# A graph network on one core: the normed rows laid into the edge sums' tile ahead of the sums, and the sums moved from layer two's second pass to the passages of layers three and four

## The chip, the cores and the metric

One core of one Trainium2 chip. The core has five engines: TensorE (PE, with PEld for its weight loads), VectorE (DVE), ScalarE (ACT), GpSimd (POOL) and SyncE (SP), and 16 DMA engines. The metric is device microseconds (us) of one launch.

## What the kernel computes

The reference is a two-layer graph network with 6250 nodes of 256 features and 100000 edges. Cut to what matters here, its second layer is:

```python
xn = _layernorm(x)
agg = xn.at[dst].add(xn[src])                  # second edge sums
gnn = (deg_isqrt[:, None] * agg) @ weight
mix = x_mix                                    # of xn, four times:
#   h = layernorm(x_mix)
#   x_mix += softmax(q) @ (softmax_over_nodes(k)^T @ v) @ Wo + bo
#   x_mix += gelu(layernorm(x_mix) @ W1 + b1) @ W2 + b2
x = x + gnn + mix
x = x + top2_of_6_experts(layernorm(x))
```

`agg` is the node's own normed row plus the sum of the normed rows of the nodes that have an edge to it. It needs nothing of the four mixing layers, so it can be summed at any time before `gnn`, beside them.

## The kernel before, in words

The nodes are cut into 50 tiles of T = 125 rows, and two times two tiles (two slots of two tiles) make a body of a pass; a pass has NP = 13 bodies, of which the last has one slot. The five engines run programs of their own, each written out in order, and meet at semaphores; no scheduler moves anything.

The program's order is: a sort of the edges for the first layer, the first layer (A0, B0, C0), then for each of the four mixing layers n = 0 to 3 a first pass `A1.n` and a second pass `B1.n`, then `C1` (the product with the gnn weight, and the routing), then the experts. `A1.n` makes q, k and v and keeps the running context of the softmax over nodes. Since the context needs all nodes, there is a **passage** between `A1.n` and `B1.n`, the function `make_context`, which is a chain across three engines: DVE norms the context (`KR` L1690, `GN` L1693), PE transposes it (L2543), ACT copies it out, PE multiplies it (L2549), DVE masks it (`CNTA`, L1697), PE multiplies it with Wo (L2555), ACT copies it to `MM`, and DVE clears the running context (L1700, L1701), which is the step "cleared". Then body 0 of `B1.n` begins: attention (L2412), the residual and a layernorm on DVE, a transpose (L2403), and the two products of the feed-forward network. Its body ends with a bias add on DVE, L2128.

The second edge sums are cut into 110 **turns** of 8 gathers (`RING` = 8, `NS` = 880 in all). In a turn POOL gathers eight times 128 normed rows from `xn1_d` in memory into the ring `rows` (L1047), DVE makes eight one-hot matrices of the destinations (`one_hots`, L1785), PE multiplies rows and one-hots into four groups of 128 x 257 (`sum_groups`, L2458, two matmuls and two weight loads of each kind a group), and DVE adds each group to its tile of `SUM[1]` (`add_groups`, L1795). Column 256 of `SUM[1]` collects the degree. A gather can be issued once the row of the ring that it fills has been read by PE. Some 24 of the 440 groups, the last six turns, are padding: each of their lanes fetches one and the same row, and they add nothing. Before the first turn DVE decodes the sorted records in `take_records` (L1831 and after).

Before the change the turns lie in second passes only: four in each of the last two bodies of `B1.1`, four in each of the 13 bodies of `B1.2`, four in each body of `B1.3` but the last, which has two. There the sums' steps stand between the steps of the pass. POOL clears the whole of `SUM[1]` after C0. The node's own row is added in `C1`: `hT` accumulates on PE a transpose of the normed rows, loaded again by SP into `ZT`, and one of `SUM[1]` (L2841). DVE adds the gnn product to the state at L2205.

## Time and profile before

| | |
|---|---|
| median of 3 runs | 6441.45 us (6436.95 to 6447.4) |
| profiled execution | 6439.29 us, its span 6437.5 us |
| PE busy | 5272.9 us, 82% of the span |
| DVE, POOL, ACT busy | 3451.1, 4148.6 and 1311.5 us |
| bytes moved by DMA | 477.62 MB, 74 GB/s over the span |

The profile is one execution, 2.2 us below the median and inside the range of the three runs. Busy time is the time in which an engine executes, whatever bounds the kernel there. PE's clock has two levels, 1.2 and 2.4 GHz; the profile gives the granted clock of a stretch as a mean between 0.50 and 1.00 of the higher one.

### The profile page before, as it was taken

To read this page: it belongs to the slowest core of one execution; us is meant where nothing else is said; L and a number is where in the kernel's file an instruction comes from. 1 tells how busy PE (TensorE), PEld (TensorE's weight loads), DVE (VectorE), ACT (ScalarE), POOL (GpSimd) and SP (SyncE) were. 2 spreads that over 40 slices of the span, in tenths; PEclk is the share of its full clock that TensorE was granted. 3 is DMA by queue.
4 is the path that set the end of the run, shared out by engine and by line. 5 is a ranking of instruction groups with operands and counts; after the bars stand their busy time and mean duration, and the time that the engine had idled before them with its cause. 6 is when DMAs were issued, how large, how long until landed. Compare 5 with 4: busy or idle time off the path is not lost.

```text
span 6437.5 us, 88397 instructions
## 1 busy us (share of the span) xinstructions
PE 5272.9 (82%) x24977; PEld 4426.3 (69%) x24977; DVE 3451.1 (54%) x9881; ACT 1311.5 (20%) x2962; POOL 4148.6 (64%) x5009
## 2 busy tenths in 40 slices
PE   0066666149999999989999999899999999987794
PEld 0055555027777777768888788778887788866783
DVE  8887777134555555447445644464545644447223
ACT  0021111001111111124223422241112411111340
POOL 6988888875555555588888885407674066735106
PEclk9987888569999999999999999999999999998895
DMA  1032221033333333721101100213333144453324
GB/s 42 7 90 84 65 64 53 4 108 98 99 99 98 99 99 100 93 46 45 23 17 30 45 17 22 81 50 102 103 102 89 53 111 115 111 90 94 97 90 131
DMA packets 319778, 477.62 MB, mean 74 GB/s; under 512 B 99008, under 2 KB 240054, under 8 KB 319470
## 3 DMA queue, kind: packets, MB, share of 16 engines
q0 software_dynamic: 153136, 262.81, 16.7%
q1 hardware_dynamic: 166334, 211.17, 10.8%
q8 instruction: 137, 2.24, 0.1%
q14 instruction: 171, 1.40, 0.1%
HBM read 371.27 MB, written 102.33 MB: 74 GB/s over the span
## 4 chain that ended last, share of the span: by engine, by line
PE 65%; POOL 15%; DMA 7%; DVE 6%; issue 5%; ACT 1%; DVEq 1%; SPq 0%; POOLq 0%; ACTq 0%
PE bank L2412 17%; PE bank L2423 13%; POOL scratch_sorted L1040 10%; PE bank L2640 5%; PE bank L2473 5%; PE bank L2458 5%; PE bank L2622 5%; DMA scratch_sorted<-sb_FREE 4%; POOL sb_rest L1057 3%; PE bank L2909 3%; PE bank L2765 3%; PE bank L2403 2%; DMA sb_rows<-scratch_xn,sb_row_of 2%; PE bank L2951 1%; PE bank L2617 1%
## 5 line engine op out<-in xcount | busy, mean ns | idle before, releaser
L1047 POOL DMA_INDIRECT sb_rows<-scratch_xn,sb_row_of x1760 | 1721.5, 978 | 1432.6 <-PE bank L2458 605.5
L1040 POOL DMA_INDIRECT scratch_sorted<-sb_FREE x1564 | 1614.2, 1032 | 349.2 <-issue 271.5
L2423 PE MATMUL bank<-sb_work_FT,sb_W 128*128 128x250 f32 x4400 | 1007.3, 380 | 20.1 <-ACT sb_work_FT L1127 15.6
L1127 ACT ACTIVATE sb_HT<-bank,sb_cols 128x250 f32<-128x250 f32 x1333 | 553.7, 467 | 1991.4 <-PE bank L2622 1061.9
L2423 PEld LDWEIGHTS bank<-sb_work_FT,sb_W 128*128 128x128 f32 x4400 | 845.7, 193 | 135.0 <-ACT sb_work_FT L1127 23.3
L2412 PE MATMUL bank<-sb_W,sb_HT 128*125 128x256 f32 x4000 | 892.2, 379 | 0.7 <-ACT sb_HT L1127 0.7
L2412 PEld LDWEIGHTS bank<-sb_W,sb_HT 128*125 128x125 f32 x4000 | 751.7, 188 | 114.5 <-ACT sb_HT L1127 1.1
L2473 PE MATMUL bank<-sb_rows,sb_work_TM 128*125 128x257 f32 x1760 | 474.1, 393 | 206.9 <-DMA sb_rows<-scratch_xn,sb_row_of 204.4
L1057 POOL MEMSET sb_rest<- 128x320 f32 x1442 | 562.4, 390 | 0.8
L2473 PEld LDWEIGHTS bank<-sb_rows,sb_work_TM 128*125 128x125 f32 x1760 | 331.1, 192 | 281.3 <-issue 191.2
L1795 DVE TENSOR_TENSOR sb_FREE<-sb_FREE,bank 125x257 f32 x440 | 186.0, 423 | 627.4 <-PE bank L2458 591.0
L1850 DVE TENSOR_TENSOR sb_STATE<-sb_STATE,bank 125x257 f32 x440 | 185.8, 422 | 621.4 <-PE bank L2473 591.8
L2458 PE MATMUL bank<-sb_rows,sb_work_TM 128*125 128x257 f32 x1760 | 442.3, 390 | 38.8 <-DMA sb_rows<-scratch_xn,sb_row_of 30.0
L2458 PEld LDWEIGHTS bank<-sb_rows,sb_work_TM 128*125 128x125 f32 x1760 | 326.0, 190 | 116.1 <-DMA sb_rows<-scratch_xn,sb_row_of 40.6
L2622 PE MATMUL bank<-sb_work_FT,sb_FREE 128*128 128x250 f32 x1600 | 391.6, 387 | 0.0
L2640 PE MATMUL bank<-sb_FREE,sb_HT 128*125 128x256 f32 x1600 | 383.6, 383 | 0.0
L1127 ACT ACTIVATE sb_work_FT<-bank,sb_cols 128x250 f32<-128x250 f32 x400 | 192.4, 566 | 926.6 <-PE bank L2403 926.5
L2412 PE MATMUL bank<-sb_W,sb_work_FT 128*125 128x256 f32 x1600 | 364.4, 383 | 18.7 <-ACT sb_work_FT L1127 18.6
L2412 PEld LDWEIGHTS bank<-sb_W,sb_work_FT 128*125 128x125 f32 x1600 | 296.6, 189 | 66.4 <-ACT sb_work_FT L1127 18.1
L2622 PEld LDWEIGHTS bank<-sb_work_FT,sb_FREE 128*128 128x128 f32 x1600 | 287.3, 189 | 67.2 <-issue 41.2
L2640 PEld LDWEIGHTS bank<-sb_FREE,sb_HT 128*125 128x125 f32 x1600 | 293.2, 188 | 48.7 <-issue 8.4
L1118 POOL DMA_INDIRECT sb_HT<-scratch_ys,sb_srec x100 | 97.4, 974 | 344.7 <-DMA scratch_ys<-sb_work_KT 314.6
(393 smaller groups left out, 7070.4 us busy)
## 6 DMA issues: line engine op xcount, KB each, us to landing
sb_rows<-scratch_xn,sb_row_of POOLq DMA_INDIRECT x1760, 2.8
scratch_sorted<-sb_FREE POOLq DMA_INDIRECT x1564
scratch_qT<-sb_work_QF SPq DMA_DIRECT2D x100, 250.0 KB
sb_work_QF<-scratch_qT SPq DMA_DIRECT2D x100, 250.0 KB
sb_work_XC<-in_x SPq DMA_DIRECT2D x50, 250.0 KB
sb_work_ZT<-scratch_xn SPq DMA_DIRECT2D x50, 250.0 KB
sb_W<-in_L_mix_W SPq DMA_DIRECT2D x9, 1024.0 KB
sb_work_XC<-scratch_zs SPq DMA_DIRECT2D x28, 256.0 KB, 2.7
```

The source lines that it names most:

```text
L1040: nc.gpsimd.indirect_dma_start(out=sorted_d[e], out_offset=bass.IndirectOffsetOnAxis(ap=pos[e][0:n, c:c + 1], axis=0), in_=rec[e][0:n, 2 * ...
L1047: nc.gpsimd.indirect_dma_start(out=rows[:, t % RING, 0:D], out_offset=None, in_=table, in_offset=bass.IndirectOffsetOnAxis(ap=row_of[:, t: ...
L1057: nc.gpsimd.memset(rest[:], 0.0).then_inc(rested, 1)
L1127: return nc.scalar.activation(dst, source, func, **k)
L2412: ins = nc.tensor.matmul(dst[:, t, :], source[:, k, T * t:T * t + T], w[:, k, :], start=(begin and k == k0 and t == 0), stop=(end and k == ...
L2423: ins = nc.tensor.matmul(dst[:, b, :], w[:, k0 + k, 128 * (b0 + b):128 * (b0 + b) + 128], source[:, k, :], start=(n == 0), stop=(n == 2 * ...
L2458: nc.tensor.matmul(PSUMS[u // 2 % 2][0:T, 0:D + 1], onehot[:, u, :], rows[:, u, :], start=(u % 2 == 0), stop=(u % 2 == 1)).then_inc(row_fr ...
L2473: nc.tensor.matmul(PSUMS[g % 2][0:T, 0:D + 1], onehot[:, u % RING, :], rows[:, u % RING, :], start=(u % 2 == 0), stop=(u % 2 == 1)).then_i ...
L2622: ins = nc.tensor.matmul(acc[:, b, :], w0_up[:, k, at:at + 128], FT[j % 2][:, k, :], start=False, stop=(k == 1), skip_group_check=True)
L2640: ins = nc.tensor.matmul(acc[:, t, :], HT[:, j % 2, (2 * p + b) % 4, T * t:T * t + T], w0_down[:, 2 * p + b, :], start=False, stop=(p == 7 ...
L2765: ins = nc.tensor.matmul(PC[k][:, 0:D + 1], KT[s][:, t, 128 * k:128 * k + 128], ZA[j % 2][:, s, t, 0:D + 1], start=(s == 0 and t == 0), st ...
L2909: ins = nc.tensor.matmul(whole(dst)[:, b, :], w[:, k, 128 * b:128 * b + 128], source[:, k, :], start=(k == 0), stop=(k == 1))
```

## The change

No turn lies in `B1.1` any more. The passages of layers n = 2 and n = 3 get three turns each, and all 13 bodies of `B1.2` and of `B1.3` four each: 55 turns for each of the two layers. SP loads the normed rows into `SUM[1]` after the last load of `B1.1`, in two DMAs that together carry 6.4 MB, so that the sums are added to them; POOL then clears the degree column alone, and `hT` in C1 is a plain transpose of `SUM[1]`, with half the matmuls and no load. The decoding of the records and the wait for the 6.4 MB stand on DVE in the middle of `A1.2` (after body 6), with the one-hots of the passage's first turn; in `A1.3` those one-hots alone.

```diff
-TURNS = {f"B1.{n}": 4 for n in range(1, LAYERS)}
-TURNS_FROM = {"B1.1": NP - 2}
-TURNS_BEFORE, _turns = {}, 0
+BETWEEN = 3
+TURNS = {f"B1.{n}": 4 for n in (LAYERS - 2, LAYERS - 1)}
+TURNS_BEFORE, BETWEEN_FROM, _turns = {}, {}, 0
 for _phase in TURNS:
-    TURNS_BEFORE[_phase] = _turns - TURNS[_phase] * TURNS_FROM.get(_phase, 0)
-    _turns += TURNS[_phase] * (NP - TURNS_FROM.get(_phase, 0))
-LAST_TURNS = TURNS[f"B1.{LAYERS - 1}"] - (_turns - NS // RING)
-assert 0 <= LAST_TURNS <= TURNS[f"B1.{LAYERS - 1}"]
+    BETWEEN_FROM[_phase] = _turns
+    TURNS_BEFORE[_phase] = _turns + BETWEEN
+    _turns += BETWEEN + TURNS[_phase] * NP
+assert _turns == NS // RING
...
-        xn1_read = [sem(f"xn1_read_{s}") for s in range(2)]
...
                 pairs_late(sp, load_b1, load_for_next)
+                if n == LAYERS - 3:
+                    sp.wait_ge(sums_zeroed, 1)
+                    for part_of in (slice(0, 112), slice(112, T)):
+                        sp.dma_start(SUM[1][part_of, :, 0:D], tiles(xn1_d)[part_of]).then_inc(sums_loaded, 16)
...
-            def load_xn1(j, s):
-                n = 4 * j + 2 * s
-                sp.dma_start(ZT[s], tiles(xn1_d)[:, n:n + 2, :]).then_inc(xn1_read[s], 16)
-
-            for s in range(2):
-                load_xn1(0, s)
...
                 wait(sp, c1_pe.done("hT", j))
-                for s in (slots_of(j + 1)):
-                    load_xn1(j + 1, s)
...
             wait(pool, c0_pe.end())
-            nc.gpsimd.memset(free_all[0:T, :], 0.0).then_inc(sums_zeroed, 1)
+            nc.gpsimd.memset(SUM[1][:, :, D:D + 1], 0.0).then_inc(sums_zeroed, 1)
...
                         ins = nc.vector.tensor_scalar(GN[:, k, :], CTXA[:, k, 0:D], KR[:, k, :], None, ALU.mult)
                     ins.then_inc(context_step, 1)
+                    add_groups_between(phase, 0, 0, 4)
+                    one_hots_between(phase, 1)
                     wait(dve, context(phase, "mixed"))
                     for k in range(2):
                         ins = nc.vector.tensor_tensor(CNTA[:, k, :], PC[0][:, 128 * k:128 * k + 128], blocks[:], ALU.mult)
                 ins.then_inc(context_step, 1)
+                if phase != "A0":
+                    add_groups_between(phase, 1, 0, 4)
+                    one_hots_between(phase, 2)
                 wait(dve, context(phase, "ready"))
                 nc.vector.memset(RUN[:], LOWEST)
                 nc.vector.memset(CTX[:], 0.0).then_inc(context_step, 1)
...
+            def add_groups_between(phase, k, g0, g1):
+                following = phase.replace("A", "B")
+                if following in TURNS:
+                    add_groups(1, BETWEEN_FROM[following] + k, g0, g1)
+
+            def one_hots_between(phase, k):
+                following = phase.replace("A", "B")
+                if following in TURNS:
+                    one_hots(BETWEEN_FROM[following] + k)
...
                 for j in range(-1, NP + 1):
                     body_a1(j)
+                    if j == NP // 2 and f"B1.{n}" in TURNS:
+                        if n == LAYERS - 2:
+                            take_records(1)
+                            dve.wait_ge(sums_loaded, 32)
+                        one_hots(BETWEEN_FROM[f"B1.{n}"])
...
+                    if first(i):
+                        add_groups_between(phase, 2, 0, 2)
                     norm(phase, i, slots, lambda s: state(i, s),
...
                         normed(s, ZT[s], state(i, s), 1).then_inc(*dve_done.add(phase, "z", slots, s))
+                    if first(i):
+                        add_groups_between(phase, 2, 2, 4)
                     one_hots_beside(phase, i, 0)
...
-                    if phase in TURNS_FROM and isinstance(i, int) and i == TURNS_FROM[phase]:
-                        dve.wait_ge(sums_zeroed, 1)
-                        take_records(1)
-                        one_hots_beside(phase, i, 0)
...
                 else:
+                    sum_groups_between(phase, 0, 0, 2)
                     wait(pe, context(phase, "normed"))
...
                     ins.then_inc(context_step, 1)
+                    sum_groups_between(phase, 0, 2, 4)
                     wait(pe, context(phase, "turned_out"))
...
                     ins.then_inc(context_step, 1)
+                    sum_groups_between(phase, 1, 0, 2)
                     wait(pe, context(phase, "masked"))
...
                 ins.then_inc(context_step, 1)
+                if phase != "A0":
+                    sum_groups_between(phase, 1, 2, 4)
...
                         tokens(ptok(PB[s]), QF[s], MM).then_inc(*pe_done.add(phase, "att", slots, s))
+                    if first(i):
+                        sum_groups_between(phase, 2, 0, 4)
...
                     for s in (slots_of(j + 2)):
-                        wait(pe, (xn1_read[s], 16 * (j + 3)))
-                        sums = SUM[1][:, 4 * (j + 2) + 2 * s:4 * (j + 2) + 2 * s + 2, 0:D]
-                        for k in range(2):
-                            for t in range(2):
-                                for n, part_of in enumerate((ZT[s], sums)):
-                                    ins = nc.tensor.matmul(pfeat(PA[s])[:, k, T * t:T * t + T],
-                                                           part_of[:, t, 128 * k:128 * k + 128], ident[0:T, 0:T],
-                                                           start=(n == 0), stop=(n == 1))
+                        ins = turn_tok(pfeat(PA[s]), SUM[1][:, 4 * (j + 2) + 2 * s:4 * (j + 2) + 2 * s + 2, 0:D])
                     ins.then_inc(*c1_pe.add("hT", j + 2))
```

(`sum_groups_between` calls `sum_groups` under the same condition as `add_groups_between` calls `add_groups`; `slots_of`, `turn_tok` and `tokens` are as before.)

How the order changes, at three places. First PE, in the passage from `A1.2` to `B1.2`; `sb_HT` holds the context and `GN`, `sb_rows` the gathered rows, `sb_work_TM` the one-hots, `sb_work_ZT` the normed state of body 0. Before:

```order
L2403 MATMUL bank<-sb_ident,sb_work_QT 128x125 x4
L2543 MATMUL bank<-sb_ident,sb_HT 128x128 x4
L2549 MATMUL bank<-sb_HT,sb_W 128x128 x4
L2555 MATMUL bank<-sb_W,sb_HT 128x256 x2
L2412 MATMUL bank<-sb_MM,sb_work_QF 125x256 x8
L2403 MATMUL bank<-sb_ident,sb_work_ZT 128x125 x8
```

Now (L2414 was L2403, L2560 was L2543, L2567 was L2549, L2574 was L2555, L2423 was L2412 and L2469 was L2458):

```order
L2414 MATMUL bank<-sb_ident,sb_work_QT 128x125 x4
L2469 MATMUL bank<-sb_rows,sb_work_TM 125x257 x4
L2560 MATMUL bank<-sb_ident,sb_HT 128x128 x4
L2469 MATMUL bank<-sb_rows,sb_work_TM 125x257 x4
L2567 MATMUL bank<-sb_HT,sb_W 128x128 x4
L2469 MATMUL bank<-sb_rows,sb_work_TM 125x257 x4
L2574 MATMUL bank<-sb_W,sb_HT 128x256 x2
L2469 MATMUL bank<-sb_rows,sb_work_TM 125x257 x4
L2423 MATMUL bank<-sb_MM,sb_work_QF 125x256 x8
L2469 MATMUL bank<-sb_rows,sb_work_TM 125x257 x8
L2414 MATMUL bank<-sb_ident,sb_work_ZT 128x125 x8
```

Half a turn (four matmuls) stands ahead of the transposes, half behind them; half of the second turn ahead of the product with Wo and half behind it; the third turn whole between attention and the transpose of body 0.

Second DVE, at the end of the same passage; `sb_FREE` is `SUM[1]`, `sb_RUN` and `sb_CTX` are cleared for the next layer, `sb_STATE` is the first add of body 0. Before:

```order
L1693 TENSOR_SCALAR sb_HT<-sb_HT,sb_KR 128x256 x2
L1697 TENSOR_TENSOR sb_HT<-bank,sb_blocks 128x128 x2
L1700 MEMSET sb_RUN 128x2
L1701 MEMSET sb_CTX 128x258
L2092 TENSOR_TENSOR sb_STATE<-sb_STATE,bank 125x2x256 x2
L2096 TENSOR_TENSOR sb_STATE<-sb_STATE,sb_rowA 125x2x256 x2
```

Now (L1690 was L1697, L1696 and L1697 were L1700 and L1701, L1791 was L1795, L1781 was L1785, L2103 was L2092):

```order
L1791 TENSOR_TENSOR sb_FREE<-sb_FREE,bank 125x257
L1787 TENSOR_LOAD sb_gblk
L1787 ISA x2
L1791 ISA
L1791 TENSOR_TENSOR sb_FREE<-sb_FREE,bank 125x257
L1781 TENSOR_TENSOR sb_work_TM<-sb_iota_t,sb_srec 128x1000
L1696 MEMSET sb_RUN 128x2
L1697 MEMSET sb_CTX 128x258
L2103 TENSOR_TENSOR sb_STATE<-sb_STATE,bank 125x2x256 x2
L2107 TENSOR_TENSOR sb_STATE<-sb_STATE,sb_rowA 125x2x256 x2
```

The second turn's four adds (two are shown, each with the load of its tile's number) and the third turn's one-hots now stand ahead of the two memsets, whose end is "cleared".

Third SP, between `B1.1` and `A1.2`: `sb_work_QF` is the last load of `B1.1`, `sb_W` the weights of the next second pass, `scratch_qT` the stores of q in the first pass. Before:

```order
L920 DMA sb_work_QF<-scratch_qT 128x500
L713 DMA sb_W<-in_L_mix_W 128x2x1024
L713 DMA sb_W<-in_L_mix_W 128x8x256
L713 DMA sb_rowA<-in_L_mix_bo 125x256
L713 DMA sb_rowB<-in_L_mix_b 125x256
L903 DMA scratch_qT<-sb_work_QF 128x500 x25
L920 DMA sb_work_QF<-scratch_qT 128x500 x2
```

Now (L915 was L920, L708 was L713, L898 was L903):

```order
L915 DMA sb_work_QF<-scratch_qT 128x500
L927 DMA sb_FREE<-scratch_xn 112x50x256
L927 DMA sb_FREE<-scratch_xn 13x50x256
L708 DMA sb_W<-in_L_mix_W 128x2x1024
L708 DMA sb_W<-in_L_mix_W 128x8x256
L708 DMA sb_rowA<-in_L_mix_bo 125x256
L708 DMA sb_rowB<-in_L_mix_b 125x256
L898 DMA scratch_qT<-sb_work_QF 128x500 x25
```

The two loads of the normed rows stand ahead of the weights and of the stores of q on the same queue.

## Rows read from the trace of the kernel before

**Rows 1.** page, part 5 (groups of instructions): busy us, mean ns | idle before

```profile
L1795 DVE TENSOR_TENSOR sb_FREE<-sb_FREE,bank 125x257 f32 x440 | 186.0, 423 | 627.4 <-PE bank L2458 591.0
```

**Rows 2.** windows, ends of second passes: us, engines' busy, PEclk, DMA share, GB/s

```profile
3433.65:3479.73 46.08, 43.69 (x204) 38.05 (x204) 15.28 (x50) 12.20 (x29) 40.94 (x63) 1.00 0.02 1
4042.91:4139.12 96.21, 79.21 (x333) 62.79 (x332) 39.37 (x93) 12.57 (x30) 68.16 (x69) 0.91 0.33 92
4847.84:4891.66 43.82, 43.77 (x206) 37.92 (x205) 20.93 (x56) 8.24 (x21) 31.27 (x33) 1.00 0.33 94
4891.66:4930.76 39.10, 31.98 (x128) 24.15 (x126) 14.22 (x33) 4.16 (x10) 29.97 (x31) 0.91 0.38 104
5640.58:5695.60 55.02, 47.87 (x206) 38.31 (x205) 20.10 (x48) 8.26 (x21) 31.67 (x33) 0.97 0.88 89
5695.60:5725.55 29.95, 24.36 (x96) 19.13 (x94) 7.60 (x16) 4.15 (x10) 8.89 (x9) 0.89 0.52 56
```

**Rows 3.** windows, layer four's first pass, its passage, and the start of C1

```profile
5090.00:5100.00 10.00, 9.69 (x55) 8.48 (x54) 6.82 (x15) 5.15 (x12) 0.00 (x0) 1.00 0.14 52
5106.74:5131.52 24.78, 13.01 (x44) 9.52 (x45) 10.50 (x37) 2.79 (x6) 0.00 (x0) 0.65 0.30 88
5727.00:5745.00 18.00, 10.97 (x51) 10.02 (x52) 4.51 (x24) 1.07 (x2) 0.00 (x0) 0.72 0.61 158
```

**Rows 4.** timeline, first turn in B1.1: start, us, what, x, [idle before <-releaser]

```profile
4046.33 0.62 DVE L1831 TENSOR_SCALAR sb_row_of<-sb_srec 128x880 f32<-128x880 f32 x1
4049.45 1.20 DVE L1785 TENSOR_TENSOR sb_work_TM<-sb_iota_t,sb_srec 128x1000 f32<-128x1000 f32 x1
4050.26 1.28 POOL L1047 DMA_INDIRECT sb_rows<-scratch_xn,sb_row_of  x1 [86.12 <-DVE sb_row_of L1834]
4053.38 0.50 PEld L2458 LDWEIGHTS bank<-sb_rows,sb_work_TM 128*125 128x125 f32 x2 [10.61 <-DMA sb_rows<-scratch_xn,sb_row_of]
```

**Rows 5.** timeline, the passage between A1.3 and B1.3

```profile
5106.74 0.17 DVE L1690 RECIPROCAL sb_KR<-sb_HT 128x2 f32<-128x2 f32 x1
5108.20 0.63 PE L2543 MATMUL bank<-sb_ident,sb_HT 128*128 128x128 f32 x4 [0.72 <-DVE sb_HT L1693]
5111.83 2.07 PE L2555 MATMUL bank<-sb_W,sb_HT 128*128 128x256 f32 x4 [0.58 <-DVE sb_HT L1697]
5114.60 0.06 DVE L1700 MEMSET sb_RUN<- 128x2 f32 x1 [2.83 <-ACT sb_MM L1127]
5115.19 6.58 PE L2412 MATMUL bank<-sb_MM,sb_work_QF 128*125 128x256 f32 x16 [1.29 <-DVE sb_CTX L1701]
5129.72 1.93 PE L2403 MATMUL bank<-sb_ident,sb_work_ZT 125*128 125x125 f32 x8 [7.95 <-DVE sb_work_ZT L1382]
5134.23 0.95 POOL L1047 DMA_INDIRECT sb_rows<-scratch_xn,sb_row_of  x1 [0.30 <-issue]
5138.28 1.90 PE L2458 MATMUL bank<-sb_rows,sb_work_TM 128*125 128x257 f32 x8
```

**Rows 6.** timeline, SyncE's queue around the end of B1.1

```profile
4030.08 0.34 SPq L920 DMA_DIRECT2D sb_work_QF<-scratch_qT  x1
4169.56 26.90 SPq L903 DMA_DIRECT2D scratch_qT<-sb_work_QF  x6
```

**Rows 7.** DMA issues: what, queue, op, count, KB each, us to landing

```profile
sb_FREE<-in_L_ffn_W SPq DMA_DIRECT2D x1, 2048.0 KB, 15.4
```

**Rows 8.** chain that ended last, start of C1: start, us, what

```profile
5727.16 5.26 DMA sb_work_ZT<-scratch_xn
5732.55 6.83 PE bank L2841 x32
```

**Rows 9.** groups in C1: busy us, mean ns | idle before, releaser

```profile
L2841 PE MATMUL bank<-sb_ident,sb_work_ZT 125*128 125x125 f32 x200 | 41.9, 293 | 8.4 <-DMA sb_work_ZT<-scratch_xn 8.4
L2841 PE MATMUL bank<-sb_ident,sb_FREE 125*128 125x125 f32 x200 | 40.6, 286 | 0.0
```

**Rows 10.** waits in C1: us in total, times, longest us

```profile
DVE sb_LM L2232 <- ACT sb_LG L1127: 14.5, 10, 3.1
```

10 lines of the change are left out of this document (5 added, 5 removed).

## The prediction, as it was put on record

> **What bounds the kernel now.** I read the page first: PE is the busiest engine with 82% of the span. An average over stages that differ says little, so I then read windows, from the start of the bias add that ends one body to that of another. Body 11 of B1.2, with four turns in it, is 43.82 us long and PE is busy for 43.77 of them at clock 1.00 [rows 2]: there PE bounds, and a turn costs its PE work. The last two bodies of B1.1, also with turns, are 96.21 us long while PE is busy for 79.21; the same bodies of B1.0, without turns, take 46.08 [rows 2]. The first pass is full too, PE 9.69 of 10 us, while the passage behind it has PE busy for 13.01 of 24.78 us at clock 0.65 [rows 3]. Holes in PE are thus in the passages, in ends of passes, and at the start of C1 (10.97 of 18.00 us) [rows 3]. The timeline of the passage shows a chain from engine to engine [rows 5]: each piece of work waits for the last one, and what is put between two pieces lengthens it only as far as it outlasts the hole.
>
> **1. B1.1 loses its eight turns.** Its last two bodies then do what those of B1.0 do: 46.08 instead of 96.21 us [rows 2], **-50.1**. This includes the decoding of the records and PE's first wait for rows, 10.61 us [rows 4].
>
> **2. Decoding and one-hots in the first passes.** From the start of the decoding to the end of the first one-hots DVE is taken for 4046.33 to 4050.65, 4.3 us [rows 4]. In A1.2 this stands in the middle of a pass in which PE is busy for 97% [rows 3] and DVE feeds it, so I let nearly all of it through: +4, and +1 in A1.3 for one-hots of 1.20 us [rows 4]. **+5** in sum. Below, it is 2, if the buffers between the engines hold half of it; above it is 6, the 5.5 us of the three pieces and some of the clock.
>
> **3. Three turns in each of two passages.** I follow the passage of layer four by its own times [rows 5]. Today DVE starts at 5106.74, PE transposes at 5108.20, multiplies with Wo at 5111.83, and DVE clears at 5114.60 with attention at 5115.19. Turn one has its eight rows in the ring, since its one-hots are made in the pass ahead. Half a turn takes PE 1.90 us [rows 5]. The first half goes ahead of the transposes, where PE waits only 0.72 us today: they are 1.2 late. The second goes behind them, where ACT copies. Rows come free from 5108.20 - 0.72 = 5107.5 on, and POOL gathers turn two, 0.95 us each and 0.30 between, 1.25 us in all [rows 5]; from a gather's issue to the first weight load that uses it lie 3.1 us (4050.26 to 4053.38) [rows 4]. The first half of turn two is then whole at 5107.5 + 3 x 1.25 + 3.1 = 5114.4, ahead of the product with Wo, which thus starts at about 5115.3 instead of 5111.83; the small delays of turn one lie within this. The last row is there at 5107.5 + 7 x 1.25 + 3.1 = 5119.4. PE's last group needs half of 1.90 / 2 more, 0.5 us, the last add 0.42 [rows 1], the one-hots of turn three 1.20 [rows 4], and then DVE clears: at about 5121.6 instead of 5114.60, +7. Attention starts as much later. Turn three's matmuls stand behind attention, where PE waits 7.95 us for body 0's norm [rows 5]; two of their adds stand ahead of that norm and cost 0.85 us, up to 1.7 with their wait. Its gathers start once turn two is read, and their last row is there about 5130, ahead of the transpose that moves from 5129.72 to 5138. **+9 a passage, +18.** Below, 6 a passage, if clearing is late by 7 but a clock that has not fallen gives 2 to 3 us back in attention (6.58 us [rows 5]); above, 16, if also turn three's rows are waited for, with 1.25 us for each of six rows.
>
> **4. The end of B1.3.** By the code the last six turns are padding, whose lanes fetch one row. The trace shows them as slow: the DMA share is 0.88 and 0.52 in the last two bodies of B1.3, against 0.33 in B1.2 [rows 2]. With some 40 gathers there that is (55.02 x 0.88 + 29.95 x 0.52) / 40 = 1.6 us a gather, 12.6 us a turn; in B1.2 it is 43.82 x 0.33 / 32 = 0.45 us, and the 11 us that PE needs for a turn bound. Now the last two bodies have eight turns instead of six. Two of body 11 are good, 21.9 us, two are slow, 25.2, and the last body has four slow ones, 50.4: 97.5 us instead of 84.97 [rows 2], **+12.6**. Below, +8, if slow rows that were gathered ahead hide a third of this; above, +22, if the last body's adds and feed-forward network (29.95 us with two turns) lie behind the last gathers and not beside them.
>
> **5. C1.** `hT` loses 200 of its 400 matmuls, 40.6 to 41.9 us of PE's modelled busy time [rows 9], but these overlap: the 32 of the first body take 6.83 us at a low clock [rows 8], and some half of that at the full one, 3.4 us a body, of which 1.7 go. DVE waits behind `hT` and ACT's copy for its softmax, 14.5 us in 10 waits [rows 10]; this wait vanishes, and then DVE's own chain bounds. So about 1.3 us for each of 11 bodies, -14. At the start PE waits for no load any more, 5.26 us, and turns in 3.4 instead of 6.83 us [rows 8], of which C1's other beginnings give back some: -6. **-20.** Below, -28: 5.26 + 3.4 at the start and 1.7 a body. Above, -8: the start alone.
>
> **6. The load of 6.4 MB.** It is issued just after 4030.08 [rows 6]. The first store of q in A1.2, at 4169.56 now, comes 50.1 us earlier, at 4119; that leaves 89 us. DVE waits for the load only in the middle of A1.2, later still. At the rate of the 2 MB load, 15.4 us [rows 7], it takes 48 us: hidden by B1.1's last two bodies and A1.2's beginning, **0**. At that of the 256 KB load at the start of C1, 5.26 us and thus 49 GB/s [rows 8], it takes 131 us, 42 more than there is; but in that stretch other transfers run too, 158 GB/s in all [rows 3], at which it would take 40. I take 0. POOL's clear of one column instead of the tile stands where POOL waits anyway, 86.12 us ahead of its first gather [rows 4]: 0.
>
> The sum is -50.1 + 5 + 18 + 12.6 - 20 = -34.5: 6404.8 for an execution like the profiled one, 6439.29, and **6407 us** against the median, 2.2 us above it.
>
> **Rivals.** *Passages bound by gathers.* Two turns in each passage have no row gathered ahead. If the 10 us of POOL time (8 x 1.25) of both lie on the chain, a passage costs 20 instead of 9, 22 us more in two: 6429. For it: POOL begins only once PE has read a row. Against it: PE's holes, 0.72 + 7.95 us and the copies of ACT, are in the chain anyway.
>
> *The sums keep the clock up.* Today the passage is at clock 0.65 [rows 3] after a first pass at 1.00, and the start of C1 at 0.72. With sums in the holes, the passage could go at 1.00: attention in half of its 6.58 us and the transposes ahead of the feed-forward network in half of 1.93 [rows 5], 4 us a passage back; and C1 could start at 1.00, PE's 10.97 us in 0.72 of that, 3 us. In sum 11 us: 6396, and 6390 where the small products go faster too. The Trainium skill's page "TensorE: Matmul & The Clock Gate" has in its part on the clock gate a table of two states, 1.2 GHz after idling and 2.4 GHz after work; by it the sums would give this rival's 6396, while a C1 with half of its turning gone could idle to the lower clock and give the next one's 6421. The rows agree so far as the clock lies lower where PE has holes [rows 3]; where between the levels a mended hole would leave it, none shows.
>
> *C1 gives nothing back but its start.* DVE's chain or a falling clock takes the 1.3 us a body: 6421.
>
> *Slower: the load stands in the way.* The weights and the stores of q stand behind the 6.4 MB on SP's queue. If the load runs below 72 GB/s (6.4 MB in 89 us), A1.2's stores are late, their buffers are not freed, and the first pass stops. At 49 GB/s it costs 42 us, 6449; below 47 GB/s, 136 us, the kernel is slower than before by more than can be told. For it: the rate of the loads of the same rows at the start of C1 [rows 8]. Against it: that stretch's 158 GB/s [rows 3] and the 2 MB in 15.4 us [rows 7]. The Trainium skill's page "DMA: Bandwidth & Descriptors", under "Queues, rings and completion order", says that each DMA engine consumes its ring's descriptors in order, which speaks against the change: by it the small stores can't pass the load. No row here shows one DMA waiting for another.
>
> **How the numbers follow.** A measurement of this kernel can tell about 0.2%, 12.9 us, from no change, by the three runs' spread of 10 us. Chances: the forecast 0.58; bound gathers 0.14, half of them within 0.2%; the clock kept 0.12; C1 giving nothing 0.08; the load in the way 0.08, half of it slower. So faster 0.58 + 0.07 + 0.12 + 0.08 = 0.85, same 0.11, slower 0.04. The terms' bounds (-3 and +1, -6 and +14, -5 and +9, -8 and +12), taken as independent, give 6395 to 6428 about the forecast; with the two nearest rivals 6390 to 6430.
>
> **What would show it.** In B1.1's last two bodies 46 us, no gather. In the passages, "cleared" some 7 us later after the start of the chain than now, with PE's and DVE's waits for gathered rows ahead of the product with Wo, and body 0's transpose 8 to 9 us later. In A1.2 a hole of PE of some 4 us after body 6. In the last two bodies of B1.3, 95 to 100 us, with waits for gathers. In C1, `hT` of 16 matmuls, no wait of DVE at L2232, and a stage about 20 us shorter. On SP's queue, stores of q that are on time. The prediction is wrong if the passages cost over 16 us each, if DVE waits for the load in A1.2, or if bodies of C1 are as long as before.

## The result and the profile after

The changed kernel takes 6422.06 us (median of 7 runs, 6415.54 to 6426.48), the kernel before 6440.60 on the same chips (7 runs, 6435.90 to 6449.35): a ratio of 0.9972, 95% interval 0.9961 to 0.9983. It is 18.5 us faster; forecast were 34.5 us and the range 6390 to 6430. The profiled execution of the changed kernel is the fastest of its seven, 6415.54 us with a span of 6413.4, against 6439.29 and 6437.5 before; stages are compared between these two.

The windows of the changed kernel that answer to [rows 2] and [rows 3] (us, busy time of PE, PEld, DVE, ACT and POOL, granted clock, DMA share, GB/s). In this order: the last two bodies of B1.1; the passages of layers three and four, each from its first step to the bias add of body 0; the same passages to their last step; the last two bodies of B1.3; C1's start and its bodies, from the first add of the gnn product to the first of the last slot.

```profile
4042.89:4089.35 46.46, 43.78 (x205) 38.01 (x204) 13.67 (x49) 12.58 (x30) 0.00 (x0) 1.00 0.49 89
...
4266.94:4349.10 82.16, 70.14 (x310) 58.18 (x311) 37.61 (x102) 12.64 (x27) 55.60 (x56) 0.94 0.43 123
5069.93:5154.76 84.83, 70.89 (x309) 59.46 (x310) 37.63 (x102) 12.30 (x26) 56.03 (x56) 0.90 0.41 112
...
4266.94:4283.25 16.31, 11.18 (x52) 7.91 (x52) 6.73 (x15) 2.21 (x4) 11.53 (x12) 1.00 0.45 129
5069.93:5089.35 19.42, 12.75 (x52) 9.82 (x52) 6.73 (x16) 2.21 (x4) 14.03 (x14) 0.82 0.54 151
5614.47:5660.67 46.20, 44.31 (x206) 37.76 (x205) 20.09 (x49) 8.26 (x21) 31.15 (x33) 1.00 0.79 102
5660.67:5714.11 53.44, 38.81 (x128) 26.12 (x126) 13.20 (x26) 4.16 (x10) 25.31 (x25) 0.84 0.87 73
...
5714.11:5729.50 15.39, 8.42 (x27) 6.79 (x28) 5.32 (x23) 1.06 (x2) 0.00 (x0) 0.67 0.41 137
...
5729.50:5909.57 180.07, 134.63 (x657) 109.51 (x655) 143.50 (x689) 38.03 (x90) 94.45 (x80) 0.84 0.27 73
```

The same stretches of the kernel before, where they were not shown yet (the two passages with body 0, C1's start and its bodies):

```profile
4315.08:4386.96 71.88, 60.12 (x261) 50.60 (x262) 30.39 (x88) 12.29 (x26) 31.36 (x32) 0.86 0.34 97
5106.74:5178.75 72.01, 60.24 (x261) 50.65 (x262) 30.41 (x89) 12.29 (x26) 31.36 (x32) 0.86 0.30 87
5725.55:5744.45 18.90, 10.53 (x48) 9.58 (x48) 5.32 (x24) 1.07 (x2) 0.00 (x0) 0.73 0.56 146
5744.45:5935.61 191.16, 153.65 (x934) 132.27 (x934) 137.38 (x690) 38.03 (x90) 94.44 (x80) 0.92 0.36 99
```

Read stage by stage, each the difference of two windows:

| stage | forecast | measured |
|---|---|---|
| end of B1.1 | -50.1 | 96.21 to 46.46: -49.8 |
| A1.2 and A1.3 | +5 | +1.6 and -0.9: +0.7 |
| passages with body 0 | +18 | 71.88 to 82.16 and 72.01 to 84.83: +23.1 |
| end of B1.3 | +12.6 | 84.97 to 99.64: +14.7 |
| C1's start | -6 | 18.90 to 15.39: -3.5 |
| C1's bodies | -14 | 191.16 to 180.07: -11.1 |
| the 6.4 MB load | 0 | no wait: 0 |

These sum to -25.9; the rest of the kernel gives back 1.8, which makes the spans' 24.1. (A1.2 went from 4139.12 to 4315.08 before and from 4089.35 to 4266.94 now, A1.3 from 4930.76 to 5106.74 and from 4894.83 to 5069.93.)

The costliest stage that was forecast too small is the passage. Its timeline in layer four, with start, duration, what, and in brackets the engine's idle time and what ended it:

```profile
5069.93 0.17 DVE L1681 RECIPROCAL sb_KR<-sb_HT 128x2 f32<-128x2 f32 x1
...
5071.36 0.94 POOL L1038 DMA_INDIRECT sb_rows<-scratch_xn,sb_row_of  x1 [175.02 <-PE bank L2469]
...
5074.45 0.82 SPq L915 DMA_DIRECT2D sb_work_QF<-scratch_qT  x2
...
5075.06 1.19 DVE L1781 TENSOR_TENSOR sb_work_TM<-sb_iota_t,sb_srec 128x1000 f32<-128x1000 f32 x1
5075.11 1.96 POOL L1038 DMA_INDIRECT sb_rows<-scratch_xn,sb_row_of  x1 [0.30 <-issue]
5075.32 0.83 SPq L921 DMA_DIRECT2D sb_work_XC<-scratch_x  x2
...
5077.37 0.95 POOL L1038 DMA_INDIRECT sb_rows<-scratch_xn,sb_row_of  x1 [0.30 <-PE bank L2469]
...
5082.20 1.22 PE L2469 MATMUL bank<-sb_rows,sb_work_TM 128*125 128x257 f32 x2 [3.87 <-DMA sb_rows<-scratch_xn,sb_row_of]
...
5083.21 1.91 PE L2574 MATMUL bank<-sb_W,sb_HT 128*128 128x256 f32 x4
...
5089.35 0.06 DVE L1696 MEMSET sb_RUN<- 128x2 f32 x1
```

The first gather of turn two is issued at 5071.36 and the fourth at 5075.11, just as SP issues four loads of 250 KB for body 0 (q at 5074.45, the residual rows at 5075.32). Its row is there at 5082.20, 7.1 us after its issue, where the forecast took 3.1. The product with Wo (L2574) follows only then, at 13.3 us after the first step, before at 5.1 [rows 5], and the last step comes after 19.4 us instead of 7.9. The fourth gather's own issue takes 1.96 us beside DVE's one-hots, so the fifth starts 2.26 us behind it (5077.37) and not 1.25.

C1's start, in the timeline of the changed kernel:

```profile
5716.01 0.20 DVE L2179 TENSOR_SCALAR sb_DG<-sb_FREE 125x50 f32<-125x50 f32 x1 [0.43 <-DVE sb_STATE L2145]
...
5719.64 0.07 DVE L2192 MEMSET sb_srec<- 125x8 f32 x1
...
5719.85 1.90 PE L2414 MATMUL bank<-sb_ident,sb_FREE 125*128 125x125 f32 x8 [6.64 <-DVE sb_srec L2192]
...
5722.98 6.40 PE L2423 MATMUL bank<-sb_W,sb_work_FT 128*125 128x256 f32 x16 [1.24 <-ACT sb_work_FT L1118]
...
5729.50 1.66 DVE L2216 SCALAR_TENSOR_TENSOR sb_STATE<-bank,sb_DY,sb_STATE 125x256 f32<-125x256 f32 x4 [8.59 <-PE bank L2423]
```

PE still waits, 6.64 us instead of 7.91: no longer for the load [rows 8] but for DVE's second cleared counter (L2192), which stands behind the roots of the degrees (from 5716.01). One line ahead of C1's loop, `pe.wait_ge(routing_cleared, 2)`, was hidden behind the load. The product with the gnn weight (L2423, L2412 before) has become slower. In the kernel before it was

```profile
5740.60 3.72 PE L2412 MATMUL bank<-sb_W,sb_work_FT 128*125 128x256 f32 x16 [1.24 <-ACT sb_work_FT L1127]
```

at a granted clock of 1.00, behind transposes that took 6.83 us at the lower level (0.50) [rows 8]; now it takes 6.40 us at 0.57, behind 1.90 us of transposes.

In C1's bodies DVE's wait for ACT's copy ahead of the softmax, 14.5 us in [rows 10], is nearly gone:

```profile
DVE sb_LM L2243 <- ACT sb_LG L1118: 1.5, 2, 1.2
```

The load of 6.4 MB, on SP's queue in the changed kernel:

```profile
4030.46 19.00 SPq L927 DMA_DIRECT2D sb_FREE<-scratch_xn  x2
4091.66 0.90 SPq L708 DMA_DIRECT2D sb_W<-in_L_mix_W  x2
...
4118.89 149.76 SPq L898 DMA_DIRECT2D scratch_qT<-sb_work_QF  x25
```

and in a window from its issue on:

```profile
4030.46:4064.00 33.54, 32.87 (x159) 28.77 (x158) 13.28 (x45) 8.54 (x20) 0.00 (x0) 1.00 1.05 197
...
4070.00:4080.00 10.00, 8.90 (x44) 7.68 (x43) 4.45 (x14) 2.78 (x7) 0.00 (x0) 1.00 0.00 0
```

197 GB/s for 33.5 us are 6.6 MB, and nothing moves any more from 4070 on: the load was over by about 4064, 55 us ahead of the first store of q at 4118.89.

### The profile page after: what moved, and what is told of

The parts are those of the page before. It is cut to its first block, busy times and chain, and to the rows that moved or that the text cites. A ratio compares the mean times of both kernels' runs of the same rounds, so it can differ in the third digit from the quotient of the medians.

```text
span 6413.4 us, 87776 instructions
## 1 busy us (share of the span) xinstructions
PE 5248.5 (82%) x24677; PEld 4398.1 (69%) x24677; DVE 3454.7 (54%) x9881; ACT 1311.4 (20%) x2962; POOL 4139.2 (65%) x5009
## 4 chain that ended last, share of the span: by engine, by line
PE 64%; POOL 15%; DMA 7%; DVE 7%; issue 5%; ACT 1%; DVEq 1%; SPq 0%; ACTq 0%; POOLq 0%
PE bank L2423 17%; PE bank L2434 14%; POOL scratch_sorted L1031 10%; PE bank L2661 5%; PE bank L2489 5%; PE bank L2643 5%; PE bank L2469 5%; DMA scratch_sorted<-sb_FREE 4%; POOL sb_rest L1048 3%; PE bank L2925 3%; PE bank L2786 3%; DMA sb_rows<-scratch_xn,sb_row_of 2%; PE bank L2414 2%; PE bank L2967 1%; PE bank L2638 1%
## 5 line engine op out<-in xcount | busy, mean ns | idle before, releaser
L2423 PE MATMUL bank<-sb_W,sb_HT 128*125 128x256 f32 x4000 | 894.3, 380 | 0.7 <-ACT sb_HT L1118 0.7
L2423 PEld LDWEIGHTS bank<-sb_W,sb_HT 128*125 128x125 f32 x4000 | 753.1, 188 | 115.2 <-ACT sb_HT L1118 1.1
L1791 DVE TENSOR_TENSOR sb_FREE<-sb_FREE,bank 125x257 f32 x440 | 185.8, 422 | 616.0 <-PE bank L2469 580.2
L2469 PE MATMUL bank<-sb_rows,sb_work_TM 128*125 128x257 f32 x1760 | 442.6, 390 | 36.0 <-DMA sb_rows<-scratch_xn,sb_row_of 25.3
L2469 PEld LDWEIGHTS bank<-sb_rows,sb_work_TM 128*125 128x125 f32 x1760 | 325.3, 190 | 114.4 <-DMA sb_rows<-scratch_xn,sb_row_of 39.7
L2423 PE MATMUL bank<-sb_W,sb_work_FT 128*125 128x256 f32 x1600 | 385.9, 399 | 18.4 <-ACT sb_work_FT L1118 18.3
L2423 PEld LDWEIGHTS bank<-sb_W,sb_work_FT 128*125 128x125 f32 x1600 | 312.0, 199 | 73.8 <-ACT sb_work_FT L1118 19.1
```

Of the source, the lines that this page charges most:

```text
L2423: ins = nc.tensor.matmul(dst[:, t, :], source[:, k, T * t:T * t + T], w[:, k, :], start=(begin and k == k0 and t == 0), stop=(end and k == ...
L2469: nc.tensor.matmul(PSUMS[u // 2 % 2][0:T, 0:D + 1], onehot[:, u, :], rows[:, u, :], start=(u % 2 == 0), stop=(u % 2 == 1)).then_inc(row_fr ...
```

## The experiments

The theory after the result: the turns cost no less in the passages than elsewhere, because their gathers set the pace there (a turn is 8 x 1.25 us of POOL's issuing [rows 5]), and a late row lengthens the chain; the slow rows of the padding cost the end of B1.3; and in C1 another wait and PE's lower clock take back part of the gain. The first rival: the passages are longer because an emptied ring starts late behind them, and the last body because its gathers have nothing beside them. Every time below is set against runs of the kernel before that were taken with it on the same chip. Their median was 6436.30 for four kernels (no turns in the passages, the residual rows late, spread rows in the changed kernel, C1's part alone), 6434.28 for three (spread rows in the kernel before, four things mended, PE kept busy) and 6432.40 for the other four. The changed kernel was not run again beside them; what is said to lie below it is a difference to its 18.5 us. The intervals of the ratios are 6 to 10 us to either side, so that many of these kernels can't be told from one another by their whole time. In the profiles, the stretch up to layer one's passage took 3039.8 to 3057.1 us in kernels in which no edit touches it; that is why stages are compared.

**Without the turns in the passages.** The last six turns, which are padding and add nothing, are left out of the sums.

```diff
-BETWEEN = 3
+BETWEEN = 0
...
-            for t in range(NS):
+            for t in range(_turns * RING):
                 gather(1, xn1_d, t)
```

> The changed kernel without the six turns in the passages, and with the last six turns, which are padding and add nothing, left out of the sums; 52 turns beside each of the two second passes. Theory (the six turns cost 23 us in their passages, about 3.8 us each, and the slow gathers 14 us): from the start of the passage to the end of body 0 of the second pass it takes 72 us again in both layers instead of 82.2 and 84.8, the last two bodies of B1.3 take 83 to 86 instead of 99.6, and the kernel is at 6380 to 6390. Rival (the passages are longer because the first bodies behind them start with an empty ring, whether turns lie in the passage or not): they stay at 78 us or more, and the kernel stays above 6395.

Measured: 6367.98 us, ratio 0.9893 (0.9878 to 0.9908), 68.3 us below the kernel before. The passages with body 0, in windows of this kernel:

```profile
4277.24:4348.00 70.76, 58.66 (x261) 49.77 (x262) 30.39 (x89) 12.28 (x26) 31.13 (x32) 0.88 0.34 98
5066.80:5139.00 72.20, 60.42 (x261) 50.90 (x262) 30.32 (x89) 12.41 (x26) 31.24 (x32) 0.86 0.31 87
```

The median is lower than expected (6380 to 6390), the profiled execution is not, at 6382.05 us. The last two bodies of B1.3, without padded rows, take 81.6 us. The passages are as long as before, so the rival falls: the ring that starts empty costs nothing there. Against this kernel the three turns cost 82.16 - 70.76 = 11.4 us in layer three and 84.83 - 72.20 = 12.6 in layer four, 3.8 to 4.2 us a turn. In a full body of B1.2 a turn costs less: 46.14 us with four turns against 32.4 without any in B1.0, 3.4 each. The passages' holes gave no discount.

**The residual rows of body 0 loaded after the passage.** SP waits for "cleared" ahead of the first loads into `XC` in B1.3.

```diff
                     if phase == f"B1.{LAYERS - 1}":
+                        if first(i):
+                            wait(sp, context("A1.%d" % (LAYERS - 1), "cleared"))
                         for s in slots:
```

> The changed kernel, with the loads of the residual rows for body 0 of B1.3 issued only after the passage's last step instead of at its beginning. Theory (in the passage of layer four a gathered row came 7 us after its issue because 1 MB of loads for body 0 was under way on the same DMA engines): the longest wait of PE for rows falls from 3.9 to under 2 us, the step clears after 16 to 17 us instead of 19.4, as in layer three, and the kernel is 2 to 4 us faster, near 6419. Rival (the late row is due to POOL's own issue, which took 1.96 us beside DVE's one-hots): the passage stays within 1 us of 19.4 us and the kernel at 6422.

Measured: 6419.65 us, ratio 0.9975 (0.9966 to 0.9985), 16.7 us below the kernel before. In the whole time this can't be told from the changed kernel; in the stage it can. The passage of layer four in this kernel's timeline, where POOL's issue beside the one-hots (1.95 us) is as before:

```profile
5072.73 1.95 POOL L1040 DMA_INDIRECT sb_rows<-scratch_xn,sb_row_of  x1 [0.30 <-issue]
...
5076.45 0.70 PE L2471 MATMUL bank<-sb_rows,sb_work_TM 128*125 128x257 f32 x2 [0.73 <-DMA sb_rows<-scratch_xn,sb_row_of]
...
5079.70 1.31 PE L2471 MATMUL bank<-sb_rows,sb_work_TM 128*125 128x257 f32 x4 [1.23 <-DMA sb_rows<-scratch_xn,sb_row_of]
...
5084.07 0.06 DVE L1698 MEMSET sb_RUN<- 128x2 f32 x1
```

The fourth row is there 3.7 us after its issue instead of 7.1, the longest wait for a row is 1.23 us instead of 3.87, and the last step comes 16.5 us after the first, as in layer three's 16.3. The theory of the loads holds, with 2.9 us: with half of the 1 MB moved away, the row is no longer late. POOL's slow issue is not what made it late.

**The second and third turn moved behind attention and behind the transpose of body 0.** On PE (and likewise on DVE, whose adds and one-hots follow):

```diff
-                    sum_groups_between(phase, 1, 0, 2)
                     wait(pe, context(phase, "masked"))
...
-                if phase != "A0":
-                    sum_groups_between(phase, 1, 2, 4)
...
                     if first(i):
-                        sum_groups_between(phase, 2, 0, 4)
+                        sum_groups_between(phase, 1, 0, 4)
...
+                    if first(i):
+                        sum_groups_between(phase, 2, 0, 2)
+                        up(0)
+                        sum_groups_between(phase, 2, 2, 4)
+                        up(1)
+                        sum_groups_beside(phase, i, 0, 0, 4)
```

> The changed kernel, with the passages' second turn moved behind attention of body 0 and the third behind its transpose, so that only the first turn, whose rows are there, lies in the passage. Theory (the gathers of the second turn are what makes the passage long): the last step clears after 9 to 10.5 us instead of 16.3 and 19.4, body 0 behind it takes 69 to 72 us instead of 65.6, since two turns cost there what a turn costs where PE is full, 3.4 us each, and each layer is 2 to 6 us shorter: 6411 to 6418. Rival (the turns cost 3.8 us each wherever they lie): what the passage loses, body 0 gains within 1.5 us, and the kernel stays at 6420 to 6423.

Measured: 6405.54 us, ratio 0.9960 (0.9946 to 0.9973), 26.9 us below the kernel before. The last step comes after 8.61 us in both layers, sooner than expected (9 to 10.5), with a whole turn in the passage, against 8.07 and 7.86 in the kernel before and 8.71 and 7.73 in the kernel without turns there: a turn whose rows are in the ring costs under 1 us there. The passage of layer three and then the passages with body 0, in windows of this kernel:

```profile
4264.14:4272.75 8.61, 6.55 (x36) 5.41 (x36) 3.98 (x10) 2.21 (x4) 5.73 (x5) 1.00 0.50 152
...
4264.14:4344.68 80.54, 68.42 (x311) 56.73 (x312) 37.80 (x102) 12.79 (x27) 57.11 (x56) 0.96 0.41 126
5065.72:5144.44 78.72, 68.24 (x310) 56.72 (x311) 37.89 (x103) 12.53 (x27) 55.70 (x56) 0.96 0.42 120
```

That is 1.6 and 6.1 us less than in the changed kernel; of the 6.1, 2.9 are the late row. Body 0 takes back 6.1 of the 7.7 us that the passage of layer three loses, and 4.7 of the 10.8 of layer four, as the two turns lie in it now. The clock has a part in it: attention behind the passage ran at a granted clock of 1.00 and took 3.69 us in both layers, in the changed kernel 5.38 us at 0.68. These 1.7 us are as much as layer three gains in all, so the run doesn't show that moving the turns gives anything beyond them.

**Rows of their own for the padded lanes.** The blank records are 128 r - 1 with a different r in each lane, instead of -1, which decodes to row 0. They still match no one-hot.

```diff
-            made(nc.gpsimd.memset(srec[:, :, 0:1], -1.0))
+            made(nc.gpsimd.iota(srec[:, :, 0], pattern=[[128, NS]], base=-1, channel_multiplier=128 * 8,
+                                allow_small_or_imprecise_dtypes=True))
```

> The changed kernel, with the blank records preset so that each padded lane fetches a row of its own instead of row 0; they still match no one-hot. Theory (the end of B1.3 is slow because the padded lanes of a gather all fetch one row): the DMA share in the last two bodies falls from 0.79 and 0.87 to about 0.4, the last body takes 40 to 43 us instead of 53.4, body 11 44 instead of 46.2, so 13 to 16 us less there, and at the end of the first layer's sums, which has the same padding, more on top: in all 6390 to 6409. Rival (the last body is long because its gathers have no other work beside them and start late): the DMA share and the body stay within 3 us of what they are, and the kernel stays at 6420.

Measured: 6397.67 us, ratio 0.9942 (0.9928 to 0.9956), 38.6 us below the kernel before and so some 20 us below the changed one. The last two bodies of B1.3 in its windows:

```profile
5612.80:5656.97 44.17, 44.06 (x206) 37.86 (x205) 20.08 (x49) 8.26 (x21) 31.00 (x33) 1.00 0.39 111
5656.97:5694.83 37.86, 31.45 (x128) 23.54 (x126) 13.19 (x25) 4.15 (x10) 24.68 (x25) 0.95 0.34 97
```

The DMA share falls from 0.79 and 0.87 to 0.39 and 0.34, and the two bodies from 99.6 to 82.0 us. The lanes that fetch one row are what is slow; that it is the repetition, and not row 0 itself, no run separates.

**The same in the kernel before.**

> The kernel before with only the padded lanes' rows spread. Theory (the slow gathers are the padding's, so the kernel before suffers from them too, though with six turns at its end instead of eight): body 11 of B1.3 falls from 55.0 to 44 us and the last one from 30 to 29, 12 us less, and the first layer gains a few on top; the changed kernel then gains 12 to 14 us more from spread rows than it lost to the kernel before there, and the change would be worth 22 to 26 us without the padding. Rival (only the changed kernel's last body suffers): under 5 us less than the kernel before.

Measured: 6414.73 us, ratio 0.9973 (0.9963 to 0.9983), 19.6 us less than the kernel before. Its last two bodies of B1.3:

```profile
5631.27:5675.54 44.27, 44.03 (x206) 37.95 (x205) 20.12 (x49) 8.26 (x21) 31.34 (x33) 1.00 0.39 112
5675.54:5699.32 23.78, 21.43 (x96) 17.12 (x94) 7.59 (x15) 4.15 (x10) 8.78 (x9) 1.00 0.22 67
```

Here the expectation failed in an instructive way. Spread rows save 84.97 - 68.05 = 16.9 us in the kernel before and 17.6 in the changed one: the padding costs both about the same. The change's eight turns at the end cost 82.0 - 68.1 = 14.0 us more than six even with good rows; without the padding's cost the change is worth 38.6 - 19.6 = 19 us, no more than with it. What the two more turns meet in the last body of the changed kernel with spread rows is POOL's pace, as its timeline shows: POOL issues without a pause over 0.31 us from 5651.8 to 5688.96, 25 gathers at 0.99 + 0.30 us are 32 of the 37.9 us, and PE is busy for 31.5 and waits in between. No run tests this.

**C1's wait moved.** PE waits for the cleared counters where it first reads them, not ahead of C1's loop.

```diff
-            pe.wait_ge(routing_cleared, 2)
...
                     wait(pe, c1_dve.done("pair", j))
+                    if j == 0:
+                        pe.wait_ge(routing_cleared, 2)
```

> The changed kernel, with PE's wait for DVE's cleared counters moved from before C1's first transpose to the first product that reads them. Theory (without the load of the normed rows the next thing that is late is DVE's chain on the degrees, which that wait makes PE sit through, 6.64 us): PE starts C1 4 to 6 us earlier, the first add of the gnn product comes 10 to 12 us after the end of B1.3 instead of 15.4, and the kernel is 3 to 5 us faster than the changed one. Rival (C1's start is bound by DVE, which first has to make the degrees' roots, and by PE's low clock): the add comes less than 1.5 us earlier.

Measured: 6404.41 us, ratio 0.9962 (0.9948 to 0.9976), 28.0 us below the kernel before. The stage shows 4.5 us of this, 10.9 us from the end of B1.3 to the first add instead of 15.4:

```profile
5712.03 1.05 PE L2414 MATMUL bank<-sb_ident,sb_FREE 125*128 125x125 f32 x8 [2.58 <-issue]
...
5721.21 1.66 DVE L2216 SCALAR_TENSOR_TENSOR sb_STATE<-bank,sb_DY,sb_STATE 125x256 f32<-125x256 f32 x4 [4.05 <-PE bank L2423]
```

PE starts at 5712.03, 1.7 us after the last body's end (5710.34), and the transposes run at the higher clock (granted 1.00), 1.05 us for what took 1.90; the product behind them stays near the lower one (6.78 us, at 0.54). The other 5 us of the total lie outside of C1's start, in stages that the edit doesn't touch, and I don't count them to it; C1's bodies are 2.8 us longer here, 182.9 us.

**C1's part undone in the changed kernel.** POOL clears the whole tile again, the load goes, C1 loads and transposes twice as before.

```diff
-                    for part_of in (slice(0, 112), slice(112, T)):
-                        sp.dma_start(SUM[1][part_of, :, 0:D], tiles(xn1_d)[part_of]).then_inc(sums_loaded, 16)
...
-                        ins = turn_tok(pfeat(PA[s]), SUM[1][:, 4 * (j + 2) + 2 * s:4 * (j + 2) + 2 * s + 2, 0:D])
+                                for n, part_of in enumerate((ZT[s], sums)):
```

> The changed kernel with its part in C1 undone: the sums' tile is cleared whole, the 6.4 MB are not loaded, C1 loads the normed rows and transposes them and the sums as before. Theory (C1's part is worth what its stage shows, 3.5 us at the start and 4 to 11 in the bodies): 7 to 15 us slower than the changed kernel, and as the other parts are unchanged, the passages and ends take what they take in the changed kernel within 1 us. Rival (the 6.4 MB load disturbs the stages around it, and so undoing it gives something back): under 5 us slower, with B1.1's last bodies or A1.2 shorter.

Measured: 6421.52 us, ratio 0.9985 (0.9976 to 0.9994), 10.9 us below the kernel before: 7.6 less than the changed kernel gains. C1's start takes 17.2 us and its bodies 189.0, together 10.8 more than in the changed kernel. The stages around the load are the changed kernel's (46.5 us for B1.1's last two bodies, 177.4 for A1.2), and so are the passages; undoing the load gives nothing back. The last two bodies of B1.3 take 96.7 us for 99.6, which kernels with the same code there show too (96.0 to 99.8).

**C1's part alone, in the kernel before.** Here the load had to be placed ahead of B1.1's turns; I put it at the end of B1.0.

> The kernel before, with only the part of the change that lies in C1: the normed rows are loaded into the sums' tile at the end of the first second pass (B1.0), the transposes of C1 are halved, and all turns stay where they were before. Theory (the parts of the change add up, and C1's is worth what its stage shows): C1 is 13 us shorter than in the kernel before, the rest is as before, and the kernel is 11 to 15 us faster than the kernel before, near 6427. In it DVE's casts and norms beside POOL's scatters take some 0.1 to 0.2 us longer than in the kernel before, as in the changed kernel. Rival (the gain in C1 comes from the other end of the third layer's last bodies, where the changed kernel has no gathers outstanding): C1 is shorter by under 6 us.

Measured: 6905.97 us, ratio 1.0729 (1.0715 to 1.0744), 470 us slower, and by a mistake of mine. The load waits for POOL's clear, which stands behind the scatters of the second sort, and SP's queue waits with it, and all that it would issue for A1.1. SP's timeline in this kernel:

```profile
3947.88 20.70 SPq L931 DMA_DIRECT2D sb_FREE<-scratch_xn  x2
```

B1.0 ended at 3480, so SP stood still for 468 us. The run says nothing on C1's worth beyond its own stage, where C1's start and bodies took 15.4 and 187.0 us, 7.6 less than in the kernel before: between the theory's 13 and the rival's 6. It does show how near the edge the change's place for the load is: one pass earlier it would have cost 470 us. In the changed kernel POOL's clear ended at 3951.6, 79 us ahead of the load.

**Three things mended together:** spread rows, the late load, the moved wait.

> The changed kernel with the padded lanes' rows spread, the residual rows of B1.3's body 0 loaded after the passage, and C1's wait moved. Theory (the three lie in stages of their own and add up): 17.6 + 2.9 + 4 = 24.5 us less than the changed kernel, with what the first layer's sums give, 6391 to 6400. Rival (one takes the other's gain, above all the faster end of B1.3 finds C1's start waiting for other things): over 6403.

Measured: 6390.13 us, ratio 0.9935 (0.9921 to 0.9948), 42.3 us below the kernel before and so 23.8 below the changed one, where 24.5 were expected. They add up, as far as intervals of some 9 us can tell.

**And a fourth, the turns moved.**

> The changed kernel with the padded lanes' rows spread, the residual rows of B1.3's body 0 loaded after the passage, C1's wait moved, and the passages' second and third turn moved behind attention and behind the transpose of body 0. Theory (the stages add up): against the kernel with the first three alone, 1.6 us less in layer three and 3 to 4 less in layer four, whose late row is mended there already, so some 47 us less than the kernel before. Rival (with the late row gone the place of the turns no longer matters): within 2 us of the kernel with three.

Measured: 6391.74 us, ratio 0.9933 (0.9920 to 0.9947), 42.5 us below the kernel before: no different from three. The rival was right in the whole time. By stage, layer four's passage with body 0 is 2.7 us shorter (82.62 to 79.94), and layer three's 1.5 longer (82.43 to 83.88), where attention took 6.70 us, at a granted clock of 0.54, and not the 3.69 at 1.00 that it took in the kernel with the turns moved alone. The same code thus differs by 3 us in this stage with the clock.

**PE kept busy in C1.** In the kernel with three things mended, 16 transposes of a constant that nothing reads follow the gnn product in each body.

```diff
                     ins.then_inc(*c1_pe.add("gnn", j + 2))
+                    for s in (slots_of(j + 2)):
+                        for k in range(8):
+                            nc.tensor.transpose(PA[s][:, 128 * (k % 4):128 * (k % 4) + 128], ident[:], ident[:])
```

> The kernel with three things mended, with 16 transposes of a constant added in each body of C1 behind the gnn product, whose result nothing reads; they give PE work where it waits for DVE. Theory (bodies of C1 that take 17 to 21 us instead of 15.0 are those in which PE's clock was granted at the lower level, and it falls because PE has too little to do): the granted clock in C1 rises from 0.8 to over 0.9, all bodies but the first take 15.0 to 15.6, and the 12 bodies together 178 to 181 us instead of 185. Rival (the added work lies on the path, or the clock falls for the wait ahead of the router's products): 185 us or more.

Measured: 6393.52 us, ratio 0.9936 (0.9922 to 0.9949), 40.8 us below the kernel before: the whole time doesn't tell it from three. C1's bodies may, in windows of the kernel with three things mended and of this one:

```profile
5694.61:5879.77 185.16, 139.81 (x657) 112.86 (x655) 142.21 (x689) 38.03 (x90) 94.44 (x80) 0.80 0.26 71
```

```profile
5698.48:5879.43 180.95, 142.49 (x857) 121.18 (x855) 143.86 (x689) 38.01 (x90) 94.45 (x80) 0.93 0.27 73
```

With 200 more matmuls the clock rises from 0.80 to 0.93 and the bodies are 4.2 us shorter. Three bodies at the beginning still take 16.2 to 17.5 us, all later ones 15.0 to 15.8; without the added work one takes 21.1, one 17.8 and one 17.4 us, and the others 14.9 to 15.8. The direction is the theory's, but 4 us lie inside what C1's bodies differ from kernel to kernel, 180 to 187 us for the same code in nine of them, so this is likely and not settled. The Trainium skill's page "TensorE: Matmul & The Clock Gate" ("Part 1: The HAM clock gate") has two states, the lower clock when PE idles and the higher when it is busy; the rise from 0.80 to 0.93 agrees with that.

The best kernels measured with all turns kept are the one with three things mended and its two variants, 40.8 to 42.5 us below the kernel before. Without the six padded turns, the changed kernel was 68.3 us below it with no other mending.

## Why the prediction was right in its sign and too large in its gain

1. *B1.1 loses its eight turns*: right, 46.46 us as B1.0's 46.08.
2. *Decoding and one-hots in the first passes*: mis-sized, +0.7 for +5. I let nearly all of DVE's 4.3 us through because PE was 97% busy; but PE was 97% busy and DVE 68% [rows 3], so DVE had the time, and 4.3 us of it delayed A1.2 by 1.6. That A1.3 is 0.9 us shorter stays open.
3. *Three turns in each passage*: the mechanism was right and the size too small, 23.1 us for 18: 10.3 in layer three and 12.8 in layer four, where 9 each were forecast. The excess lies ahead of "cleared", which comes 8.2 and 11.6 us later than in the kernel before (7 were forecast); what follows is 2.0 and 1.3 us longer, and I had allowed 2. The step that failed is the last row of turn two at 5119.4, with each row 3.1 us after its issue: in layer four 1 MB of loads for body 0 goes out at the same time, and one row took 7.1 us. That is 2.9 us, shown by the late load. The other 1.2 to 1.7 us, in both layers, are the times of the issues, as the timeline shows and no run tests: the first gather goes out 1.4 us after the passage's first step, not 0.8 (5107.5), and the issue beside the one-hots takes a microsecond more, so that the eighth goes out after 11.2 us and not 9.5. The rival of bound gathers, 20 us a passage, was too far, though gathers set the pace.
4. *The end of B1.3*: the size was nearly right, 14.7 for 12.6, and that is partly luck. Slow rows are real and cost 17 us, but in both kernels, which end with the same six padded turns. I set a modelled 97.5 us against a measured 84.97; by the same model the kernel before takes six times 12.6, 75.6 us, and the two good turns that come in would cost 21.9. (The 1.6 us a gather give 12.8 a turn and not 12.6, and then +13.7.) The 14 us that the change adds with good rows go with the pace of POOL's gathers in a body that has too little other work to hide them.
5. *C1*: -14.6 for -20. At the start "-6, 5.26 us of load and half of the transposes" failed in two places. I took the load to be the only wait, and the wait for the counters was nearly as late: PE begins 5.7 us after the end of B1.3 instead of 7.0, 1.3 us for 5.26. And with half of the transposes gone, the product behind them fell to the lower clock: transposes and ACT's copy take 4.9 us less, where 3.4 were forecast, but the product 2.7 us more. (With the old transposes it took 3.72 us at a granted clock of 1.00 in all three profiles, the changed kernel with C1's part undone among them; with the new ones 5.1 to 6.8 us at 0.54 to 0.72 in all ten.) That makes 3.5 (8.0 with that wait moved: 18.90 to 10.87). In the bodies DVE's wait at L2232 went as foreseen, and DVE's own chain then bounds; but the term was mis-sized, since that chain grew (DVE is busy for 143.50 us instead of 137.38 with the same work; the last section shows its norms beside POOL's scatters), a body takes 15.0 us instead of 15.5 where the clock is up, and some bodies take 17 to 20. Even the 11.1 us are a favourable pair: nine profiles with the new code in C1's bodies have 179.7 to 187.0 us, 183.6 in the mean, three with the old 189.0 to 192.2, 190.8 in the mean, so that some 7 us are the better figure.
6. *The load*: right. It took some 34 us, where 48, 40 or 131 were worked out. The Trainium skill's page "DMA: Bandwidth & Descriptors" says under "Queues, rings and completion order" that each DMA engine consumes the descriptors of a ring in order. Whether A1.2's stores would stand behind the load was not put to the test, since the load had ended 55 us ahead of them.

Of the rivals, the clock kept up is half seen: the passage of layer three went at 1.00 instead of 0.61 to 0.74 in kernels without turns there, yet its gathers bound it, and attention behind it gained 1.0 us (6.36 to 5.38). C1's falling clock is half seen too, at its start and in single bodies. The sum of the terms was too large by 8.6 us, 34.5 for 25.9 in the same stages. The medians lie 18.5 us apart and the two profiled executions 24.1; the rest of the gap to the forecast is the 1.8 us of other stages and that the profiled execution of the changed kernel is 6.5 us faster than its median, that of the kernel before 1.3.

## What to carry to other kernels

Ask of a hole in the busiest engine what the work that is put into it waits for: here a turn costs PE 3.4 us and POOL 10, so a hole is filled only by turns whose rows are already there (under 1 us), and the second and third turn cost as much as in a full body or more. When a wait is taken away, look for the next wait in program order and for the time at which it would have ended: C1's start kept 6.64 of its 7.91 us of waiting until that one was moved too. And when a stage is slow, try the cause in the kernel before as well: the padding's rows were worth some 20 us in both, as much as the whole change.
